# The convolutions' operand laid out by token and batch, four batches side by side

## Chip, cores and metric

The kernel runs on one core of a Trainium2 chip. The metric is the device time of one execution in microseconds. The engines are named as in the profile: PE (TensorE, its products), PEld (its weight loads), DVE (VectorE), ACT (ScalarE), POOL (GpSimd) and SP (SyncE, which issues most DMAs).

## What is computed

The input x is (4, 512, 16, 32) in float32: four batches, 512 tokens, 512 channels. Four layers follow one another, each `x = x + layer(_gn(x))`; `_gn` normalizes each batch over 32 groups of 16 tokens with all their channels.

The first layer is a mixture of eight experts, two of them taken for each token. The other three are convolutions:

```python
x_flat = x.reshape(b, l, h * d).transpose(0, 2, 1)
outs = [_causal_dwconv(x_flat, w) for w in (w3, w7, w15)]
y = jnp.concatenate(outs, axis=1)
y = y.reshape(b, h, n_scales * d, l).transpose(0, 3, 1, 2)
return jnp.einsum('blhm,dm->blhd', y, w_mix)
```

Each channel is filtered along the tokens with a causal filter of 3, 7 and 15 taps, and each of the 16 heads mixes 96 of the 1536 filtered channels into its 32 outputs.

## The kernel before

`experts_part` (to line 1043) computes the mixture with PE at full width, its products `gate_ps`, `up_ps` (line 1020) and `y_ps` (lines 1007, 1010) reading 512 contiguous words. `conv_part` (from line 1047) computes the three convolution layers, and the change lies in it alone.

**Layout.** A token is 4p + q, with q the quarter. `stream` holds the residual: for each group j of 32 channels, 128 partitions (four quarters x 32 channels) and 512 columns, batch after batch, 128 places p each. A filter and the mix are folded into 128 x 128 matrices, one for each number of places back, a, so a head is a sum of products `matrix(a) @ operand shifted by a places`.

**Operand.** The products read the normalized stream from `split` (line 1067), in two parts, a rounded high part and the low remainder. Its layout is [partition, group, part, pair of batches, LEAD + 128 places, 2 batches]: the two batches of a pair lie side by side at each place, and four places of zeros lead each pair. So a shift by a places is a start 2a words earlier, for both batches (`moving`, line 1159). A task for one pair (`pair` 0 or 1) reads one run of 256 words, a task for all four batches (`pair` None) two runs of 256. `shared` and `single` (lines 1071, 1072) have the same layout; they hold upper halves of `split`'s partitions put together for the last shift of a unit.

**Tasks.** A layer has 22 tasks (`LAYER_ORDER`, line 94): heads 11, 12 and 6 for pair 0 and then for pair 1, ten heads for all four batches, and heads 3, 4 and 5 for pair 0 and then pair 1. A head has three units (scale, group); a unit of scale 15, 7 or 3 has four, two or one shifts, with three products each (lines 1594, 1595, 1598), and a head ends with three products from `shared` (lines 1605 to 1607) and two from `single` (1613, 1614). All add up in one PSUM bank of `head_ps`, of which there are five.

**Order around the operand.** For each piece (a group, for one pair or for all batches; 22 a layer, `PIECES`, line 100) DVE normalizes `stream` into `scaled` (line 1376 in the first layer, lines 1386 and 1388 in the others), ACT copies it into the high part of `split` (`high`, line 1279), and DVE subtracts to get the low part (`low`, line 1396). Both write with a step, as `scaled` lies batch after batch: every second word. There are two `scaled` buffers. POOL copies into `shared` (`share`, line 1235) and `single` (`tail`, lines 1246 and 1249). PE waits for `high_ok` ahead of a group's first product and for `low_ok` ahead of the first that reads the low part. When a head is done, DVE adds it to `stream` (`add`, line 1405), reading `head_ps` with a step of two words, since the bank's columns lie as the operand's. For the next layer ACT squares `stream` (line 1286), DVE reduces sums (lines 1413, 1418), and PE totals them (line 1568). The order on each engine is written out by hand. SP loads the matrices into `ring` (lines 1170 to 1190), each head's after the tasks whose places it takes.

Of the kernel before, what the change touches and what calls it, by code (L numbers as in the profile page):

```python
# [7 lines left out]
P = 128  # L8
BATCH, SEQ, D, F, E = 4, 512, 512, 1024, 8
# [19 lines left out]
GROUPS = D // HD  # L29
# [4 lines left out]
PAIR = 2  # L34
LEAD = 4
# [14 lines left out]
def head_units(h):  # L50

    return [divmod(3 * h + m, GROUPS) for m in range(3)]
# [13 lines left out]
def head_single(h):  # L66

    return next(m for m in range(3) if m not in head_shared(h))
# [66 lines left out]
SLOTS = 5  # L135
SINGLES = 3
# [19 lines left out]
def slot_free(l, i):  # L156

    tile, pair = SHARES[i]
    first = l * LAYER_TASKS + share_first(i)
    return max((n + 1 for n, (_, h, part) in enumerate(TASKS[:first])  # L160
                if TILE_SLOT[head_tile(h)] == TILE_SLOT[tile] and same_batches(part, pair)), default=None)


BANKS = 5
SCALED = 2
# [881 lines left out]
def conv_part(nc, block, lasting_ctx, acc, out, filters, lasting):  # L1047
    f32, f32r = mybir.dt.float32, mybir.dt.float32r
    ALU, ACT, AX = mybir.AluOpType, mybir.ActivationFunctionType, mybir.AxisListType
# [7 lines left out]
    with ExitStack() as ctx:  # L1057
        def sb(name, shape, dt=f32):
            return ctx.enter_context(nc.sbuf_tensor(name, shape, dt))

        def ps(name, shape):
            return ctx.enter_context(nc.psum_tensor(name, shape, f32))

        def sem(name):
            return lasting_ctx.enter_context(nc.semaphore(name))

        split = sb("split", [P, GROUPS, 2, PAIR, LEAD + P, PAIR], f32r)
        stream = sb("stream", [P, GROUPS, COLS])
        rowed = sb("rowed", [P, BATCH, QUARTERS, D])
        ring = sb("ring", [P, RING * 2 * P], f32r)  # L1070
        shared = sb("shared", [P, SLOTS, 2, PAIR, LEAD + P, PAIR], f32r)
        single = sb("single", [P, SINGLES, PAIR, LEAD + P, PAIR], f32r)
        scaled = [sb(f"scaled{i}", [P, COLS]) for i in range(SCALED)]
        squares = rowed[:, 0:PAIR].rearrange("p b q n -> p (b q) n")[:, 0:SQUARES]
        partial = [sb(f"partial{i}", [P, 2, SPANS]) for i in range(2)]
# [16 lines left out]
        head_ps = [ps(f"head_ps{i}", [P, COLS]) for i in range(BANKS)]  # L1092

        rows_in = [sem(f"rows_in{b}") for b in range(BATCH)]
        split_zeroed = sem("split_zeroed")
# [12 lines left out]
        high_ok = sem("high_ok")  # L1108
        low_ok = sem("low_ok")
        head_done = sem("head_done")  # L1110
        summed = sem("summed")
# [8 lines left out]
        def columns(pair):  # L1120

            return slice(0, COLS) if pair is None else slice(pair * COLS // 2, (pair + 1) * COLS // 2)
# [14 lines left out]
        def by_span(t):  # L1137

            return t.rearrange("p (g f) -> p g f", f=SPAN)

        def split_of(j, part, pair):

            if pair is None:
                return split[:, j, part, :, LEAD:LEAD + P, :].rearrange("p a n c -> p a c n")
            return split[:, j, part, pair, LEAD:LEAD + P, :].rearrange("p n c -> p c n")

        def by_batch(t, pair):

            if pair is None:
                return t.rearrange("p (a c n) -> p a c n", a=PAIR, n=P)  # L1150
            return t.rearrange("p (c n) -> p c n", n=P)

        def by_token(t, pair):

            if pair is None:
                return t.rearrange("p (a n c) -> p a c n", a=PAIR, n=P)
            return t.rearrange("p (n c) -> p c n", n=P)

        def moving(t, pair, back):

            if pair is None:
                return t[:, :, LEAD - back:LEAD - back + P, :].rearrange("p a n c -> p a (n c)")
            return t[:, pair, LEAD - back:LEAD - back + P, :].rearrange("p n c -> p (n c)")

        @block.sync
        def _(sp):
# [51 lines left out]
        @block.gpsimd  # L1218
        def _(pool):
            def both_parts(t, pair):  # L1220

                if pair is None:
                    return t[:, :, :, LEAD:LEAD + P, :].rearrange("p v a n c -> p v a (n c)")
                return t[:, :, pair, LEAD:LEAD + P, :].rearrange("p v n c -> p v (n c)")

            def share(l, i):
                tile, pair = SHARES[i]
                slot = TILE_SLOT[tile]
                piece = l * len(PIECES) + max(PIECE_OF[j, pair] for j in (2 * tile, 2 * tile + 1)) + 1
                pool.wait_ge(high_ok, piece)  # L1230
                pool.wait_ge(low_ok, piece)
                if slot_free(l, i) is not None:
                    pool.wait_ge(head_done, slot_free(l, i))
                for half, j in ((1, 2 * tile), (0, 2 * tile + 1)):
                    nc.gpsimd.tensor_copy(both_parts(shared[half * P // 2:(half + 1) * P // 2, slot], pair),  # L1235
                                          both_parts(split[P // 2:P, j], pair).bitcast(f32)).then_inc(shared_ok, 1)

            def tail(n):
                l, h, pair = TASKS[n]
                at = SINGLE_SLOT[h]  # L1240
                j = head_units(h)[head_single(h)][1]
                piece = l * len(PIECES) + PIECE_OF[j, pair] + 1
                pool.wait_ge(high_ok, piece)
                if single_free(n) is not None:
                    pool.wait_ge(head_done, single_free(n))
                nc.gpsimd.tensor_copy(moving(single[P // 2:P, at], pair, 0),
                                      moving(split[P // 2:P, j, 0], pair, 0).bitcast(f32)).then_inc(single_ok, 1)
                pool.wait_ge(low_ok, piece)
                nc.gpsimd.tensor_copy(moving(single[0:P // 2, at], pair, 0),
                                      moving(split[P // 2:P, j, 1], pair, 0).bitcast(f32)).then_inc(single_ok, 1)  # L1250

            for l in range(LAYERS):
                for n in range(LAYER_TASKS):
                    if n == 0:
                        tail(l * LAYER_TASKS)
                    for i in range(len(SHARES)):
                        if share_first(i) == n:
                            share(l, i)
                    if n:
                        tail(l * LAYER_TASKS + n)  # L1260

        @block.scalar
        def _(act):
# [9 lines left out]
            def high(l, i):  # L1273
                j, pair = PIECES[i]
                n = l * len(PIECES) + i
                if l:
                    act.wait_ge(head_done, last_use(l - 1, i) + 1)
                act.wait_ge(normed, n + 1)
                nc.scalar.activation(split_of(j, 0, pair), by_batch(scaled[n % SCALED][:, columns(pair)], pair), ACT.Copy).then_inc(high_ok, 1)

            def square(n):
                l, h, pair = TASKS[n]
# [53 lines left out]
        def _(dve):  # L1336
# [53 lines left out]
            def low(l, i):  # L1390
                j, pair = PIECES[i]
                n = l * len(PIECES) + i
                if l:
                    dve.wait_ge(head_done, last_use(l - 1, i) + 1)
                dve.wait_ge(high_ok, n + 1)
                nc.vector.tensor_tensor(split_of(j, 1, pair), by_batch(scaled[n % SCALED][:, columns(pair)], pair),  # L1396
                                        split_of(j, 0, pair).bitcast(f32), ALU.subtract).then_inc(low_ok, 1)

            def add(n):
                l, h, pair = TASKS[n]  # L1400
                dve.wait_ge(head_done, n + 1)
                if l == 0:
                    dve.wait_ge(streamed, PIECE_OF[h, pair] + 1)
                x = by_batch(stream[:, h, columns(pair)], pair)
                nc.vector.tensor_tensor(x, x, by_token(head_ps[n % BANKS][:, columns(pair)], pair), ALU.add).then_inc(summed, 1)  # L1405

            def reduce(r, last_task, heads, pair):

# [31 lines left out]
                dve.wait_ge(stat_step, at + STAT_STEPS)  # L1440

            lane_sums(0)
            nc.vector.memset(split[:, :, :, :, 0:LEAD, :].rearrange("p j v a n c -> p (j v a) (n c)").bitcast(f32), 0.0).then_inc(split_zeroed, 1)
            lane_centre(0)
            nc.vector.memset(shared[:, :, :, :, 0:LEAD, :].rearrange("p j v a n c -> p (j v a) (n c)").bitcast(f32), 0.0).then_inc(split_zeroed, 1)
            nc.vector.memset(single[:, :, :, 0:LEAD, :].rearrange("p j a n c -> p (j a) (n c)").bitcast(f32), 0.0).then_inc(split_zeroed, 1)
            lane_sums(1)
            lane_centre(1)
            lane_scale(0)
# [22 lines left out]
            for l in range(1, LAYERS):  # L1472
                base = (l - 1) * LAYER_TASKS
                part = PARTS * (l - 1)
# [44 lines left out]
        def _(pe):  # L1519
# [51 lines left out]
            def head(n):  # L1571

                l, h, pair = TASKS[n]
# [3 lines left out]
                pe.wait_ge(ring_in[h], 16 * RING_COUNT[i])  # L1577
                if n >= BANKS:
                    pe.wait_ge(summed, n - BANKS + 1)
                place = head_ps[n % BANKS][:, columns(pair)]  # L1580
                if pair is None:
                    place = place.rearrange("p (a n) -> p a n", a=PAIR)
                at = RING_PLACE[h]
                for u, (s, j, count) in enumerate(head_parts(h)):
                    if u:
# [15 lines left out]
                a = head_parts(h)[head_shared(h)[0]][2]  # L1601
# [7 lines left out]
                a = head_parts(h)[head_single(h)][2]  # L1609
# [88 lines left out]
```

## Time and profile before

| | |
|---|---|
| median of three runs | 1033.63 us (1033.0 to 1034.07) |
| span of the profiled execution | 1033.0 us |
| instructions of the profiled execution | 14467 |

The profile shows one execution. Line numbers (L1594) are those of the kernel. In a timeline each row has its start and its duration in us, the engine, the line, the operation, `out<-in`, the shape and a count; in brackets stands the idle time of the engine ahead of it and what ended it. Groups by shape list the count, the busy time, the mean duration of one in ns, and the idle time ahead of them with its releasers. PE's products are pipelined, so durations overlap, and the distance of two starts tells the pace. Windows give each engine's busy time in a stretch, with the number of instructions, the clock that TensorE was granted as a share of full speed (PEclk), and the DMA share.

### The profile page before, as it was taken

The numbers are of one execution on the slowest core, as the hardware profiler recorded it, in microseconds if no ns is written. First come the engines' busy times: TensorE is split into PE (matmuls) and PEld (weight loads), VectorE is DVE, ScalarE is ACT, GpSimd is POOL, SyncE is SP. The second block draws the span as 40 slices with busy tenths as digits, with TensorE's granted clock in tenths as the row PEclk, the third lists the DMA queues.
The fourth block names the chain that finished last, engine by engine and source line by source line (L and its number), as shares of the span: only waits on it lengthen the run. The fifth ranks groups of instructions, "written<-read, shape, count | busy, mean of one in ns | idle before, by whom it ended". The sixth has DMA issues, their size and how long they took to land.

```text
span 1033.0 us, 14467 instructions
## 1 busy us (share of the span) xinstructions
PE 992.5 (96%) x5077; PEld 829.1 (80%) x5078; DVE 498.2 (48%) x660; ACT 323.2 (31%) x437; POOL 255.8 (25%) x359
## 2 busy tenths in 40 slices
PE   4989999999999999999999999968999999999998
PEld 3568888888888888888887888857988898889787
DVE  6763263145136246116337155146733896489411
ACT  2613252144144144125235244122511222122223
POOL 1011112121112112111212111112534245424531
PEclk9999999999999999999999999998999999999999
DMA  9576118934971994981893994975467747674668
GB/s 371 234 263 206 22 30 334 392 107 180 393 259 28 397 393 128 409 303 28 335 389 129 396 376 138 406 222 169 143 204 169 219 143 203 165 223 144 192 152 226
DMA packets 98786, 238.12 MB, mean 231 GB/s; under 512 B 10048, under 2 KB 64576, under 8 KB 83840
## 3 DMA queue, kind: packets, MB, share of 16 engines
q1 hardware_dynamic: 90528, 214.54, 57.6%
q0 software_dynamic: 8080, 23.07, 9.5%
q8 instruction: 20, 0.33, 0.1%
q14 instruction: 14, 0.11, 0.0%
q10 hardware_dynamic: 144, 0.07, 0.0%
HBM read 129.91 MB, written 111.94 MB: 234 GB/s over the span
## 4 chain that ended last, share of the span: by engine, by line
PE 75%; DMA 8%; DVE 6%; issue 5%; SPq 4%; ACT 1%; POOL 0%; ACTq 0%; DVEq 0%; POOLq 0%
PE gate_ps L1020 15%; PE up_ps L1020 15%; PE y_ps L1007 10%; PE head_ps L1598 6%; PE head_ps L1594 6%; PE head_ps L1595 6%; PE y_ps L1010 5%; DMA w_raw<-in_w13T 4%; PE hT_ps L1032 2%; SPq L460 2%; DMA ring<-filters 1%; PE xT_ps L997 1%; DMA rowed<-acc 1%; PE head_ps L1613 1%; PE head_ps L1614 1%
## 5 line engine op out<-in xcount | busy, mean ns | idle before, releaser
L1020 PE MATMUL gate_ps<-front 128*128 128x512 f32 x560 | 176.4, 396 | 2.2 <-DVE xT_lo L867 1.5
L1020 PE MATMUL up_ps<-front 128*128 128x512 f32 x560 | 173.2, 390 | 0.0
L1594 PE MATMUL head_ps<-split,ring 128*128 128x256 f32 (+1 forms) x459 | 158.9, 346 | 4.0 <-DMA ring<-filters 2.4
L1598 PE MATMUL head_ps<-split,ring 128*128 128x256 f32 (+1 forms) x459 | 155.3, 338 | 2.2 <-DVE split L1396 2.2
L1595 PE MATMUL head_ps<-split,ring 128*128 128x256 f32 (+1 forms) x459 | 153.8, 335 | 0.0
L882 DVE TENSOR_TENSOR hidden<-silu,up_ps 128x1024 f32<-128x1024 f32 x35 | 42.7, 1221 | 228.7 <-ACT silu L641 228.7
L1020 PEld LDWEIGHTS up_ps<-front 128*128 128x128 f32 x560 | 105.4, 188 | 22.3
L1020 PEld LDWEIGHTS gate_ps<-front 128*128 128x128 f32 x560 | 102.6, 189 | 22.8 <-DVE front L831 1.8
L528 POOL DMA_INDIRECT acc<-y_row,put x35 | 67.4, 1927 | 214.4 <-ACT y_row L629 214.4
L641 ACT ACTIVATE silu<-gate_ps 128x1024 f32<-128x1024 f32 x35 | 35.9, 1024 | 267.5 <-PE up_ps L1020 267.5
L1007 PE MATMUL y_ps<-w_hi,hT_hi 128*128 128x512 f32 x280 | 112.2, 401 | 1.2 <-ACT hT_hi L623 1.2
L1007 PE MATMUL y_ps<-w_lo,hT_hi 128*128 128x512 f32 x280 | 109.3, 391 | 0.0
L1594 PEld LDWEIGHTS head_ps<-split,ring 128*128 128x128 f32 x459 | 87.0, 190 | 14.5 <-DMA ring<-filters 3.3
L1598 PEld LDWEIGHTS head_ps<-split,ring 128*128 128x128 f32 x459 | 86.9, 189 | 13.7 <-DVE split L1396 3.8
L1595 PEld LDWEIGHTS head_ps<-split,ring 128*128 128x128 f32 x459 | 87.2, 190 | 9.0
L872 DVE TENSOR_TENSOR hT_lo<-hT_ps,hT_hi 128x1024 fp32r<-128x1024 f32 x35 | 42.8, 1222 | 106.5 <-ACT hT_hi L623 101.6
L1405 DVE TENSOR_TENSOR stream<-stream,head_ps 128x256 f32<-128x256 f32 (+1 forms) x66 | 34.4, 536 | 116.3 <-PE head_ps L1614 116.2
L1235 POOL CAST shared<-split 64x1024 fp32r<-64x1024 f32 (+1 forms) x60 | 59.6, 994 | 114.9 <-issue 42.2
L1020 PE MATMUL gate_ps<-front,xT_lo 128*128 128x512 f32 x280 | 86.7, 391 | 0.0
L1020 PE MATMUL up_ps<-front,xT_lo 128*128 128x512 f32 x280 | 86.6, 391 | 0.0
L831 DVE TENSOR_TENSOR front<-w_raw,front 128x2048 fp32r<-128x2048 f32 x32 | 72.1, 2288 | 11.1 <-ACT front L594 10.9
L1010 PE MATMUL y_ps<-w_hi,hT_lo 128*128 128x512 f32 x280 | 69.3, 390 | 0.0
(198 smaller groups left out, 1435.1 us busy)
## 6 DMA issues: line engine op xcount, KB each, us to landing
filters<-rows SPq DMA_DIRECT2D x56, 1568.0 KB
w_raw<-in_w13T SPq DMA_DIRECT2D x32, 1024.0 KB, 16.4
ring<-filters SPq DMA_DIRECT2D x15, 1536.0 KB, 6.6
w_raw<-in_w2T SPq DMA_DIRECT2D x16, 1024.0 KB, 6.0
ring<-filters SPq DMA_DIRECT2D x144, 64.0 KB, 4.1
ring<-filters SPq DMA_DIRECT2D x12, 768.0 KB, 4.8
ring<-filters SPq DMA_DIRECT2D x15, 384.0 KB, 3.7
ring<-filters SPq DMA_DIRECT2D x9, 512.0 KB, 4.0
```

Source lines behind the costliest of these rows:

```text
L528: pool.indirect_dma_start(out=acc[:, :], out_offset=bass.IndirectOffsetOnAxis(put[:, 0:1].bitcast(u32), 0), in_=y_row[:, :], in_offset=Non ...
L641: nc.scalar.activation(silu[:, :].rearrange("p (a n) -> p a n", a=2), gate_ps[:, :, :], ACT.Silu).then_inc(silu_ok, 1)
L831: nc.vector.tensor_tensor(w13_lo[:, k], w13_raw[:, k], w13_hi[:, k].bitcast(f32), ALU.subtract).then_inc(w13_ok, 1)
L872: nc.vector.tensor_tensor(hT_lo[:, :, :], hT_ps[:, :, :], hT_hi[:, :, :].bitcast(f32), ALU.subtract).then_inc(hT_ok, 1)
L882: nc.vector.tensor_tensor(hidden[:, :].rearrange("p (a n) -> p a n", a=2), silu[:, :].rearrange("p (a n) -> p a n", a=2), up_ps[:, :, :], ...
L1007: nc.tensor.matmul(y_ps[:, :], hT_hi[:, k, :], b[:, k, :], start=(k == 0 and b is w2_hi), stop=False)
L1010: last = nc.tensor.matmul(y_ps[:, :], hT_lo[:, k, :], w2_hi[:, k, :], start=False, stop=(k == KF - 1))
L1020: last = nc.tensor.matmul(o[:, n, :], a[:, k, :], b[:, k, t, n * 512:(n + 1) * 512], start=(k == 0 and a is xT_hi and b is w13_hi), stop=( ...
L1235: nc.gpsimd.tensor_copy(both_parts(shared[half * P // 2:(half + 1) * P // 2, slot], pair), both_parts(split[P // 2:P, j], pair).bitcast(f3 ...
L1594: nc.tensor.matmul(place, kernel_hi, x_hi, start=(u == 0 and a == 0), stop=False)
L1595: nc.tensor.matmul(place, kernel_lo, x_hi, start=False, stop=False)
L1598: nc.tensor.matmul(place, kernel_hi, x_lo, start=False, stop=False)
```

## The change

`split`, `shared` and `single` become [.., LEAD + 128 places, 4 batches]: at each place the four batches lie side by side. A shift by a places is now a start 4a words earlier. A task for all batches reads one run of 512 words; a task for a pair reads two words of every four, 128 times. The copies of ACT and DVE write (and DVE reads) every fourth word, where they had every second. The columns of `head_ps` follow the operand: for all batches DVE's addition reads every fourth word of PSUM; for a pair the product's result still lies two by two. POOL's copies move 512 words in one run for all batches, and two of every four for a pair. Tasks, order, waits and DMAs stay as they are.

```diff
--- before.py
+++ after.py
...
         def sem(name):
-        split = sb("split", [P, GROUPS, 2, PAIR, LEAD + P, PAIR], f32r)
+        split = sb("split", [P, GROUPS, 2, LEAD + P, BATCH], f32r)
-        shared = sb("shared", [P, SLOTS, 2, PAIR, LEAD + P, PAIR], f32r)
-        single = sb("single", [P, SINGLES, PAIR, LEAD + P, PAIR], f32r)
+        shared = sb("shared", [P, SLOTS, 2, LEAD + P, BATCH], f32r)
+        single = sb("single", [P, SINGLES, LEAD + P, BATCH], f32r)
...
+        def of_pair(pair):
+            return slice(0, BATCH) if pair is None else slice(PAIR * pair, PAIR * (pair + 1))
         def split_of(j, part, pair):
-            if pair is None:
-                return split[:, j, part, :, LEAD:LEAD + P, :].rearrange("p a n c -> p a c n")
-            return split[:, j, part, pair, LEAD:LEAD + P, :].rearrange("p n c -> p c n")
-        def by_batch(t, pair):
-            if pair is None:
-                return t.rearrange("p (a c n) -> p a c n", a=PAIR, n=P)
+            return split[:, j, part, LEAD:LEAD + P, of_pair(pair)].rearrange("p n c -> p c n")
+        def by_batch(t):
-        def by_token(t, pair):
-            if pair is None:
-                return t.rearrange("p (a n c) -> p a c n", a=PAIR, n=P)
+        def by_token(t):
         def moving(t, pair, back):
-            if pair is None:
-                return t[:, :, LEAD - back:LEAD - back + P, :].rearrange("p a n c -> p a (n c)")
-            return t[:, pair, LEAD - back:LEAD - back + P, :].rearrange("p n c -> p (n c)")
+            return t[:, LEAD - back:LEAD - back + P, of_pair(pair)]
         def _(sp):
...
         def _(pool):
             def both_parts(t, pair):
-                if pair is None:
-                    return t[:, :, :, LEAD:LEAD + P, :].rearrange("p v a n c -> p v a (n c)")
-                return t[:, :, pair, LEAD:LEAD + P, :].rearrange("p v n c -> p v (n c)")
+                return t[:, :, LEAD:LEAD + P, of_pair(pair)]
             def share(l, i):
...
-                nc.scalar.activation(split_of(j, 0, pair), by_batch(scaled[n % SCALED][:, columns(pair)], pair), ACT.Copy).then_inc(high_ok, 1)
+                nc.scalar.activation(split_of(j, 0, pair), by_batch(scaled[n % SCALED][:, columns(pair)]), ACT.Copy).then_inc(high_ok, 1)
             def square(n):
...
-                nc.vector.tensor_tensor(split_of(j, 1, pair), by_batch(scaled[n % SCALED][:, columns(pair)], pair),
+                nc.vector.tensor_tensor(split_of(j, 1, pair), by_batch(scaled[n % SCALED][:, columns(pair)]),
             def add(n):
...
-                x = by_batch(stream[:, h, columns(pair)], pair)
-                nc.vector.tensor_tensor(x, x, by_token(head_ps[n % BANKS][:, columns(pair)], pair), ALU.add).then_inc(summed, 1)
+                x = by_batch(stream[:, h, columns(pair)])
+                nc.vector.tensor_tensor(x, x, by_token(head_ps[n % BANKS][:, columns(pair)]), ALU.add).then_inc(summed, 1)
             def reduce(r, last_task, heads, pair):
...
-            nc.vector.memset(split[:, :, :, :, 0:LEAD, :].rearrange("p j v a n c -> p (j v a) (n c)").bitcast(f32), 0.0).then_inc(split_zeroed, 1)
+            nc.vector.memset(split[:, :, :, 0:LEAD, :].rearrange("p j v n c -> p (j v) (n c)").bitcast(f32), 0.0).then_inc(split_zeroed, 1)
-            nc.vector.memset(shared[:, :, :, :, 0:LEAD, :].rearrange("p j v a n c -> p (j v a) (n c)").bitcast(f32), 0.0).then_inc(split_zeroed, 1)
-            nc.vector.memset(single[:, :, :, 0:LEAD, :].rearrange("p j a n c -> p (j a) (n c)").bitcast(f32), 0.0).then_inc(split_zeroed, 1)
+            nc.vector.memset(shared[:, :, :, 0:LEAD, :].rearrange("p j v n c -> p (j v) (n c)").bitcast(f32), 0.0).then_inc(split_zeroed, 1)
+            nc.vector.memset(single[:, :, 0:LEAD, :].rearrange("p j n c -> p j (n c)").bitcast(f32), 0.0).then_inc(split_zeroed, 1)
...
-                place = head_ps[n % BANKS][:, columns(pair)]
-                if pair is None:
-                    place = place.rearrange("p (a n) -> p a n", a=PAIR)
+                place = head_ps[n % BANKS][:, columns(pair)].rearrange("p (n c) -> p n c", n=P)
```

## Rows read from the trace of the kernel before

**Rows 1.** Page, busy time of each engine

```profile
PE 992.5 (96%) x5077; PEld 829.1 (80%) x5078; DVE 498.2 (48%) x660; ACT 323.2 (31%) x437; POOL 255.8 (25%) x359
```

**Rows 2.** Windows: experts, convolutions, layer change (twice), full products; columns in the first line

```profile
core 0: us, PE busy (x) PEld busy (x) DVE busy (x) ACT busy (x) POOL busy (x), PEclk, DMA share, GB/s
60.00:680.00 620.00, 617.93 (x2937) 514.34 (x2938) 252.62 (x217) 210.08 (x197) 113.29 (x139) 1.00 0.69 255
705.00:1033.00 328.00, 315.44 (x1847) 273.64 (x1845) 190.78 (x305) 82.37 (x194) 130.66 (x188) 1.00 0.63 177
811.60:826.00 14.40, 13.36 (x106) 12.62 (x105) 13.45 (x36) 4.12 (x11) 3.41 (x7) 1.00 0.69 202
826.00:843.00 17.00, 17.00 (x145) 16.99 (x143) 16.45 (x31) 4.67 (x9) 9.09 (x14) 1.00 0.39 122
843.00:905.00 62.00, 61.21 (x264) 49.20 (x263) 36.10 (x37) 12.23 (x22) 29.14 (x36) 1.00 0.66 181
```

**Rows 3.** Groups by shape, PE: count | busy us, mean ns | idle before us

```profile
L1594 PE MATMUL head_ps<-split,ring 128*128 128x512 f32 x213 | 86.6, 406 | 1.2 <-DMA ring<-filters 1.2
L1594 PE MATMUL head_ps<-split,ring 128*128 128x256 f32 x246 | 72.3, 294 | 2.9 <-ACT split L1279 1.6 <-DMA ring<-filters 1.3
L1605 PE MATMUL head_ps<-shared,ring 128*128 128x512 f32 x30 | 11.8, 395 | 0.0
L1605 PE MATMUL head_ps<-shared,ring 128*128 128x256 f32 x36 | 10.5, 291 | 0.0
```

**Rows 4.** Timeline of PE, 850 to 862 us, first and 53rd product (start us, us)

```profile
849.72 0.40 PE L1594 MATMUL head_ps<-split,ring 128*128 128x512 f32 x1
...
861.91 0.40 PE L1598 MATMUL head_ps<-split,ring 128*128 128x512 f32 x1
```

**Rows 5.** Timeline of PE, 830 to 836 us, first and 52nd product

```profile
829.82 0.29 PE L1598 MATMUL head_ps<-split,ring 128*128 128x256 f32 x1
...
835.89 0.28 PE L1595 MATMUL head_ps<-split,ring 128*128 128x256 f32 x1
```

**Rows 6.** Chain of waits in order of time, experts (start us, us, what)

```profile
444.02 3.65 PE y_ps L1007 x16
447.67 1.82 PE y_ps L1010 x8
```

**Rows 7.** Groups by shape, copies and additions of ACT, DVE and POOL

```profile
L1279 ACT ACTIVATE split<-scaled 128x512 fp32r<-128x512 f32 x30 | 20.4, 680 | 42.9 <-DVE scaled L1388 39.9 <-DVE scaled L1376 2.9
L1279 ACT ACTIVATE split<-scaled 128x256 fp32r<-128x256 f32 x36 | 15.7, 436 | 28.7 <-DVE scaled L1388 25.2 <-DVE scaled L1376 3.4
L1271 ACT ACTIVATE stream<-turn_ps 128x512 f32<-128x512 f32 x10 | 5.9, 589 | 7.8 <-PE turn_ps L1544 7.8
L1271 ACT ACTIVATE stream<-turn_ps 128x256 f32<-128x256 f32 x12 | 4.5, 378 | 8.1 <-PE turn_ps L1544 8.1
L1405 DVE TENSOR_TENSOR stream<-stream,head_ps 128x512 f32<-128x512 f32 x30 | 20.4, 685 | 102.5 <-PE head_ps L1614 102.5
L1405 DVE TENSOR_TENSOR stream<-stream,head_ps 128x256 f32<-128x256 f32 x36 | 14.0, 412 | 13.7 <-PE head_ps L1614 13.7
L1246 POOL CAST single<-split 64x512 fp32r<-64x512 f32 x30 | 20.6, 686 | 20.5 <-PE head_ps L1614 19.2
L1246 POOL CAST single<-split 64x256 fp32r<-64x256 f32 x36 | 16.7, 464 | 52.5 <-ACT split L1279 28.6 <-PE head_ps L1614 22.6
```

**Rows 8.** Timeline of DVE, a subtract into the operand and the one behind

```profile
843.32 0.69 DVE L1396 TENSOR_TENSOR split<-scaled,split 128x512 fp32r<-128x512 f32 x1
844.04 0.69 DVE L1386 TENSOR_TENSOR scaled<-stream,mean_c 128x512 f32<-128x512 f32 x1
```

**Rows 9.** Timeline of PE, waits at a layer change

```profile
824.48 0.38 PE L1598 MATMUL head_ps<-split,ring 128*128 128x256 f32 x1 [0.32 <-DVE split L1396]
...
843.98 0.50 PE L1594 MATMUL head_ps<-split,ring 128*128 128x512 f32 x1 [0.79 <-DMA ring<-filters]
...
844.55 0.39 PE L1598 MATMUL head_ps<-split,ring 128*128 128x512 f32 x1
```

## The prediction

> **What bounds the kernel now.** I read the page first: PE is busy 992.5 of 1033.0 us [rows 1]. The stretches by stage come next. They show that the convolutions run from about 705 us to the end at a granted clock of 1.00 with PE busy 315.4 of 328.0 us, while DVE has 190.8, POOL 130.7 and ACT 82.4 [rows 2]. So in this stage the end is set by the sum of PE's products, and a change of pace per product goes straight into the time. There is one exception. Where one layer passes into the next, DVE is busy 13.45 of 14.4 us and then 16.45 of 17.0 us [rows 2], and PE has its only waits there.
>
> The groups by shape give the counts [rows 3]: lines 1594, 1595 and 1598 have 213 products of 512 columns and 246 of 256 each, lines 1605, 1606, 1607, 1613 and 1614 have 30 and 36 each. That makes 3 x 213 + 5 x 30 = 789 full products and 3 x 246 + 5 x 36 = 918 pair products. Their mean durations overlap and are no pace, so I take paces from starts:
> - A full product here, two runs of 256: 52 steps from 849.72 to 861.91 us, 0.2344 us each [rows 4].
> - A pair product here, one run of 256: 51 steps from 829.82 to 835.89 us, 0.1190 us each [rows 5].
> - One run of 512 words, in the experts' products: 16 in 3.65 us, 0.2281 us each, and 8 in 1.82 us [rows 6].
>
> The second run thus costs about 6.3 ns. That is little, but it says that PE's stream of words has no slack at this pace: one break in 512 words is not absorbed.
>
> **The change part by part.** The sum is made against the profiled execution, whose span is 1033.0 us; the median of the runs is 1033.63, so 0.6 us lie around it, and I start from 1033.6.
>
> *Full products read one run.* 789 x (0.2344 - 0.2281) = -5.0 us, all of it on PE, the bound. The ends: 0, if the 6.3 ns are not the second run's, and 789 x 0.0069 = -5.4 us with the pace of the eight (0.2275).
>
> *Pair products read two words of every four.* This is the term that decides, and the trace has no such operand. The lower end is 0: the product stays at 0.1190 us. The upper end is the only break that the trace prices: 127 breaks more at 6.3 ns each, 0.80 us a product, +734 us. In between lies the nearest comparison, which is by the stretch of memory that an operand sweeps. The 256 words now lie spread over 2048 bytes, exactly those that a full product sweeps. What do the rows show of sweeping? PE's contiguous 512 words are 2048 bytes in 0.2281 us, 9.0 bytes a ns, or 9.4 on the 256 words that the full product has more than the pair (1024 bytes in 0.109 us). ACT's copy to the operand writes every other word: (680 - 436) / 256 = 0.953 ns for 8 bytes, 8.4 bytes a ns, where its contiguous copy takes (589 - 378) / 256 = 0.824 ns a word [rows 7]; that is 16% more. So leaving words out is no longer free for ACT, although it does nothing else. DVE, at (685 - 412) / 256 = 1.07 ns a word [rows 7], sweeps 7.5 bytes a ns with every other word and loses nothing: its step-two subtract takes 0.69 us, as does the contiguous one behind it [rows 8]. No row sweeps faster than 9.4 bytes a ns; a pair product that stayed at 0.119 us would have to sweep 2048 bytes in about 0.107 us, 19 a ns. I therefore take the pair product at the pace of one full run, 0.2281 us: 918 x (0.2281 - 0.1190) = +100.2 us. By ACT's 8.4 bytes a ns it would be 0.244 + 0.012 us, +126 us.
>
> *Copies to the operand (lines 1279, 1396) step by 16 bytes, not 8.* At 8.4 to 9.4 bytes a ns a word takes 1.70 to 1.90 ns; I take 1.78. DVE's subtract grows by 256 x (1.78 - 1.07) = 0.18 us for a pair and 0.36 for a full piece, ACT's copy by 256 x (1.78 - 0.95) = 0.21 and 0.42. The lower end is nothing, as the step of two cost DVE nothing. If pairs take twice as long, PE's six early pair tasks of a layer (twice 41 + 41 + 23 products, 210) need 48 us instead of 25, and DVE's work hides there; what remains in the open is the first copy and the first subtract of each of three layers, 3 x 0.4 = +1.2 us. PE's waits on filters, 1.2 + 1.3 us in all [rows 3], and the late one on DVE, 0.32 us in the second layer [rows 9] and once more in the third, mostly find cover in the longer pair stretch: I take -2.5 us of some 3.1. Together -1.3. If pairs stay fast, that cover is gone; this is the first rival.
>
> *DVE's additions (line 1405) read PSUM by 16 bytes instead of 8.* 0 to 0.38 us each; I take 0, since the step of two costs nothing against contiguous reads; DVE waits 102.5 us ahead of the full ones [rows 7].
>
> *POOL's copies.* Full ones become one run, pair ones two of four: at (686 - 464) / 256 = 0.87 ns a word [rows 7] two of four sweep 9.2 bytes a ns, so by 8.4 a pair copy grows by 0 to 0.02 us. POOL has 9.09 us of work in 17.0 [rows 2]; nothing. The zeroing on DVE writes as many words as before. No DMA, wait or order on a queue changes.
>
> Sum: 1033.6 - 5.0 + 100.2 - 1.3 = **1127.5 us**.
>
> **A rule weighed against the rows.** The rows show a step of 8 bytes free for DVE [rows 8] and 16% dearer per word for ACT [rows 7]. The Trainium skill, page "Advanced Engine Details and Errata", section "Memory Cachelines", says that SBUF has lines of 16 bytes, that two hits on a line are enough to hide its latency, and that a new line at each access costs. DVE's row agrees, ACT's only nearly. By that rule pair products, two words to a line, would stay at 0.119 us and the copies, one word to a line, would pay; that is the first rival, and its sum is 1035.0 instead of 1127.5.
>
> **The rivals.**
> *First: pairs read at full pace, single words pay.* For it: DVE's row at step two. Against it: ACT's. PE's lead at the layer change is then gone. DVE has hardly a gap from 811.6 to 843 us [rows 2], so 12 pair subtracts (0.18 each) and 3 full ones (0.36) put the subtract of 843.32 us [rows 8] 3.2 us later. PE takes its result at 844.55 us [rows 9], 0.5 us behind its end, so it loses 2.7 us, in two layer changes 5.4; the first layer, where each piece has one DVE step less, about 1. Time: 1033.6 - 5.0 + 6.4 = 1035.0 us, at the edge of what a measurement of this kernel can tell from no change (0.2%, 2.1 us).
>
> *Second, the other side: nobody pays.* Its place is the 789 full products, its price 6.3 ns each. It decides as long as a pair product grows by less than 5.0 / 918 = 5.4 ns and DVE's subtracts by little. For it: DVE's step of two is free. Time 1033.6 - 5.0 = 1028.6 us.
>
> *Third: every break costs its full 6.3 ns.* For it: that break is the only one priced. Against it: the priced break jumps over 32 bytes, the new ones over 8. Time about 1760 us.
>
> *Fourth: the change doesn't do what it says*, because the 6.3 ns belong to something else in this stage, and pairs stay free: 1033.6 us. Against it: pair products, one run in the same stage, carry 12 ns over 256 columns at 2.4 GHz, near the experts' 15 over 512, so the stage by itself adds nothing.
>
> **How the numbers follow.** The forecast has 0.50, the first rival 0.22 (0.03 faster, 0.10 same, 0.09 slower), the second 0.18, the third 0.07, the fourth 0.03. Faster 0.03 + 0.18 = 0.21, same 0.10 + 0.03 = 0.13, slower 0.50 + 0.09 + 0.07 = 0.66. The forecast's own range goes from 1075 us, a pair product halfway between 0.119 and 0.228, to 1154 us, ACT's sweep. The range over the cases goes down to 1027 us, below the second rival, and up to 1154; it leaves out the third rival and the forecast's upper tail.
>
> **What would show each step.** Full products at starts 0.228 us apart in the 512 stretch; pair products at 0.228 us apart in the early tasks, with lines 1594 to 1614 at 256 columns growing from some 0.28 to about 0.39 us and PE still busy throughout; line 1396 without POOL beside it at 0.60 us for a pair and 1.05 for a full piece, line 1279 at 0.65 and 1.1; line 1405 unchanged. Pair starts still 0.119 us apart would make the forecast wrong; PE's waits on line 1396 then tell between the first two rivals.

## The result and the profile after

The changed kernel takes 1122.67 us (median of four runs, 1121.94 to 1122.95), the kernel before 1033.85 beside it: a ratio of 1.086 [1.084, 1.0879]. The profiled execution took 1121.94 us and has a span of 1120.3, 87.3 more than before.

The groups by shape of the changed kernel, PE; its lines 1586, 1587 and 1590 were 1594, 1595 and 1598, its 1597 and 1606 were 1605 and 1614 (count | busy us, mean ns | idle before):

```profile
L1586 PE MATMUL head_ps<-split,ring 128*128 128x256 f32 x246 | 105.1, 427 | 1.4 <-ACT split L1273 1.4
L1586 PE MATMUL head_ps<-split,ring 128*128 128x512 f32 x213 | 85.9, 403 | 0.0
L1597 PE MATMUL head_ps<-shared,ring 128*128 128x256 f32 x36 | 15.4, 427 | 0.0
```

Against [rows 3] the pair products went from 294 and 291 to 427 ns, the full ones from 406 to 403. The paces are read from starts in PE's timeline of the same kernel, first a pair task, then a full stretch:

```profile
879.76 0.42 PE L1586 MATMUL head_ps<-split,ring 128*128 128x256 f32 x1
...
886.84 0.43 PE L1606 MATMUL head_ps<-single,ring 128*128 128x256 f32 x1
...
892.59 0.40 PE L1587 MATMUL head_ps<-split,ring 128*128 128x512 f32 x1
...
934.00 0.40 PE L1590 MATMUL head_ps<-split,ring 128*128 128x512 f32 x1
```

31 steps in 7.08 us are 0.2284 us a pair product, against 0.1190 [rows 5]; 179 steps in 41.41 us are 0.2313 a full one, against 0.2344 [rows 4]. A pair product now takes the time of a full one for half its columns.

Added up over the whole stage, from each product's start to the next, pair products hold 213.2 us (before 123.9) and full ones 184.7 (before 187.0). That is +89.3 and -2.3, 87.0 of the 87.3 us. PE still sets the end. In the windows (columns as in [rows 2]) it is busy 408.9 of 415.3 us, as before 315.4 of 328.0:

```profile
705.00:1120.30 415.30, 408.89 (x1848) 353.44 (x1847) 206.42 (x304) 102.35 (x194) 134.75 (x188) 0.99 0.49 138
```

What PE waited for, in us in all, times, and the longest. First the kernel before, its waits on `head_ps` from 705 us to the end, then all that the changed kernel shows for `head_ps`:

```profile
PE head_ps L1594 <- DMA ring<-filters: 2.4, 4, 0.8
PE head_ps L1598 <- DVE split L1396: 2.2, 5, 1.1
...
PE head_ps L1594 <- ACT split L1279: 1.2, 2, 0.8
```

```profile
PE head_ps L1586 <- ACT split L1273: 1.4, 2, 0.7
```

The waits on filters and on DVE are gone; the longer pair stretches cover them. The copies did become dearer. DVE's and ACT's timelines of the changed kernel show a pair and a full piece of lines 1390 and 1273 (before 1396 and 1279), and the groups by shape the addition, line 1399:

```profile
842.31 0.62 DVE L1390 TENSOR_TENSOR split<-scaled,split 128x256 fp32r<-128x256 f32 x1
873.46 1.08 DVE L1390 TENSOR_TENSOR split<-scaled,split 128x512 fp32r<-128x512 f32 x1
...
863.76 0.66 ACT L1273 ACTIVATE split<-scaled 128x256 fp32r<-128x256 f32 x1 [1.11 <-DVE scaled L1382]
873.64 1.14 ACT L1273 ACTIVATE split<-scaled 128x512 fp32r<-128x512 f32 x1 [1.73 <-DVE scaled L1382]
```

```profile
L1399 DVE TENSOR_TENSOR stream<-stream,head_ps 128x512 f32<-128x512 f32 x30 | 20.4, 684 | 116.3 <-PE head_ps L1606 116.3
```

A full subtract takes 1.08 us where it took 0.69 [rows 8], a full copy 1.14 where the mean was 0.68 [rows 7]; the addition stands at 684 ns, 685 before [rows 7]. These subtracts ran without POOL beside them; the mean of all full ones, some of them beside POOL, went from 951 to 1280 ns.

### The profile page after: what moved, and what is told of

The parts are those of the page before. It is cut to its first block, busy times and chain, and to the rows that moved or that the text cites. A ratio compares the mean times of both kernels' runs of the same rounds, so it can differ in the third digit from the quotient of the medians.

```text
span 1120.3 us, 14467 instructions
## 1 busy us (share of the span) xinstructions
PE 1086.3 (97%) x5077; PEld 909.5 (81%) x5078; DVE 515.0 (46%) x660; ACT 343.7 (31%) x437; POOL 260.2 (23%) x359
## 4 chain that ended last, share of the span: by engine, by line
PE 78%; DMA 11%; DVE 5%; SPq 3%; ACT 1%; issue 1%; ACTq 0%; POOLq 0%; DVEq 0%
PE gate_ps L1020 12%; PE up_ps L1020 12%; DMA w_raw<-in_w13T 9%; PE head_ps L1586 9%; PE head_ps L1590 9%; PE head_ps L1587 9%; PE y_ps L1007 8%; PE y_ps L1010 4%; SPq L460 3%; PE hT_ps L1032 2%; PE head_ps L1606 1%; PE head_ps L1598 1%; PE head_ps L1597 1%; PE head_ps L1599 1%; PE head_ps L1605 1%
## 5 line engine op out<-in xcount | busy, mean ns | idle before, releaser
L1586 PE MATMUL head_ps<-split,ring 128*128 128x256 f32 (+1 forms) x459 | 191.0, 416 | 1.4 <-ACT split L1273 1.4
L1590 PE MATMUL head_ps<-split,ring 128*128 128x256 f32 (+1 forms) x459 | 187.7, 409 | 0.0
L1587 PE MATMUL head_ps<-split,ring 128*128 128x256 f32 (+1 forms) x459 | 187.3, 408 | 0.0
L1586 PEld LDWEIGHTS head_ps<-split,ring 128*128 128x128 f32 x459 | 92.0, 200 | 15.0 <-issue 2.1
L1590 PEld LDWEIGHTS head_ps<-split,ring 128*128 128x128 f32 x459 | 92.2, 201 | 14.1
L1587 PEld LDWEIGHTS head_ps<-split,ring 128*128 128x128 f32 x459 | 92.2, 201 | 13.0
L1273 ACT ACTIVATE split<-scaled 128x256 fp32r<-128x256 f32 (+1 forms) x66 | 57.8, 875 | 72.5 <-DVE scaled L1382 66.3
```

The source lines that it names most:

```text
L1586: nc.tensor.matmul(place, kernel_hi, x_hi, start=(u == 0 and a == 0), stop=False)
L1587: nc.tensor.matmul(place, kernel_lo, x_hi, start=False, stop=False)
L1590: nc.tensor.matmul(place, kernel_hi, x_lo, start=False, stop=False)
```

## The experiments

Where an operand is called constant, the products read a buffer of equal numbers in place of the stream, so their heads' sums are not the layer's; the waits stay. Experiments four to six are one execution each, and only times inside their traces are used. Run beside them, the kernel before had medians of 1033.26 (experiments one to three) and 1033.06 us (the last two).

**One: the pair products alone.** The kernel before; only its pair products read two words of every four.

```diff
+        constant = sb("constant", [P, LEAD + P, BATCH], f32r)
...
+            def read(t, pair, back):
+                if pair is None:
+                    return moving(t, pair, back)
+                return constant[:, LEAD - back:LEAD - back + P, PAIR * pair:PAIR * (pair + 1)]
```

> The kernel before, with one part of the change alone: the pair products read two words of every four, from a constant buffer of the new layout; copies, additions and full products stay as before (so the heads of a pair are summed from constants). Theory (the pair products' own pace is the whole loss): pair starts 0.2285 us apart, 918 x 0.1095 = +100.5 us, less some 11 us of PE's waits and cold products that the longer stretch covers, so 1123 us, plus 2.3 us that the full products gain in the changed kernel and not here: 1125 us. Rival (the slower copies carry part of the loss): clearly below 1120 us.

Measured: 1122.64 us (1122.43 to 1126.42), ratio 1.0873 [1.0846, 1.09]. The change of PE's operand by itself makes the whole loss, within the 2.8 us of the interval. The copies' new steps, which this kernel doesn't have, cost nothing that this can tell while pairs are slow. By starts its pair products hold 212.9 us and its full ones 186.5, in the changed kernel 213.2 and 184.7. The 2.3 us by which it was expected to lie above the changed kernel don't show in the time.

**Two: the copies without slow pairs.** The changed kernel, copies by four words and all, but pairs read one constant run of 256.

```diff
+        constant = sb("constant", [P, LEAD + P, PAIR], f32r)
...
+            def read(t, pair, back):
+                if pair is None:
+                    return moving(t, pair, back)
+                return constant[:, LEAD - back:LEAD - back + P, :]
```

> The changed kernel, but the pair products read one run of 256 words from a constant buffer (so the heads of a pair are summed from constants); copies step by four words and full products read one run, as in the changed kernel. This is the prediction's first rival made real. If the copies' higher price comes into the open once pairs are fast: PE waits for the subtract at the layer changes, 1033.9 - 2.3 + 6.4 = about 1038 us. If the copies stay hidden: 1031.5 us. Pair starts 0.119 us apart in both.

Measured: 1045.52 us (1042.36 to 1046.52), ratio 1.0106 [1.0081, 1.0131]. That is more than the 1038 us expected for copies in the open, and far from the 1031.5 for hidden ones: the cover is what hides the copies. PE's waits of this kernel from 700 us on (us in all, times, longest; line 1391 is the subtract, 1274 the copy, 1244 POOL's), and its timeline around the longest:

```profile
PE head_ps L1598 <- DVE split L1391: 6.0, 9, 1.8
PE head_ps L1594 <- ACT split L1274: 2.8, 4, 0.7
...
PE head_ps L1613 <- POOL single L1244: 1.8, 2, 1.1
```

```profile
850.14 0.50 PE L1598 MATMUL head_ps<-split,ring 128*128 128x512 f32 x1 [1.80 <-DVE split L1391]
...
852.12 0.63 PE L1594 MATMUL head_ps<-split,ring 128*128 128x512 f32 x1
852.54 0.63 PE L1595 MATMUL head_ps<-split,ring 128*128 128x512 f32 x1
```

In this execution, which took 1046.42 us, PE is busy 8.61 of 11.6 us from 840 to 851.6 us, this wait included. Then follows a granted clock of 0.50 (windows, 851.6 to 855 us), the level of 1.2 GHz, and the products start 0.42 us apart.

**Three: the full products alone.** The kernel before; its full products read one constant run of 512.

```diff
+            def read(t, pair, back):
+                if pair is not None:
+                    return moving(t, pair, back)
+                return constant[:, LEAD - back:LEAD - back + P, :].rearrange("p n c -> p (n c)")
```

> The kernel before, with the full products alone reading one run of 512 words, from a constant buffer (so the heads of all batches are summed from constants); everything else as before. By the prediction's term: full starts 0.228 us apart, 5.0 us faster, 1028.9 us. By the changed kernel's trace: starts 0.231 us apart, some 2.3 us faster, 1031.5 us.

Measured: 1032.69 us (1030.23 to 1035.85, twelve runs), ratio 0.9991 [0.9979, 1.0004]: between 2.2 us gained and 0.4 lost. The -5.0 us of the prediction is excluded, and the 2.3 us of the changed kernel's starts lie at the edge. By its own starts the full products hold 186.0 us, against 187.0 in the kernel before. Kernel two stands 12.8 us above this one (the intervals are 2.6 and 1.3 us wide on either side), which is the price of the copies without cover.

**Four: products by themselves.** Groups of 24 products on `split` follow the last task, each group with another way to lay out the 256 words.

```diff
+            x = flat[:, 0:512].rearrange("p (n c) -> p n c", c=4)[:, :, 0:2]
+            for i in range(24):
+                nc.tensor.matmul(into(x.shape), weights(i), x, start=True, stop=True)
...
+            x = flat[:, 2:514].rearrange("p (n c) -> p n c", c=8)[:, :, 0:4]
+            for i in range(24):
+                nc.tensor.matmul(into(x.shape), weights(i), x, start=True, stop=True)
```

> The kernel before, with 14 groups of 24 products behind its last transposition, when the other engines are nearly idle; each group reads the operand's memory in another pattern, and nothing uses the sums. Us from start to start. Sweep theory (the price is the stretch from first to last word, some 9 bytes a ns): 2 of 4 0.228, 2 of 6 0.34, 2 of 8 0.45, 2 of 16 0.88, 4 of 8 and 8 of 16 and 16 of 32 all 0.228, 1 of 2 0.228, 1 of 4 0.45. Break theory (each of the 127 breaks costs 0.86 ns wherever it goes): 2 of 4, 2 of 6, 2 of 8, 2 of 16 all 0.228, 4 of 8 0.173, 8 of 16 0.146, 16 of 32 0.132, 1 of 2 and 1 of 4 0.34. Piece theory (each aligned piece of 16 bytes that is touched costs 1.7 ns, whatever lies between): 2 of 4 to 2 of 16 all 0.228, 4 of 8 and wider 0.119, but 4 of 8 from word 2 again 0.228, 1 of 2 0.228, 1 of 4 0.44. One run of 512: 0.228 if the other engines' traffic makes the 0.231 of the changed kernel, 0.231 if not; two runs 0.233; one run of 256 0.119.

PE's timeline of this kernel, in which each group is one row; the pace is the distance to the next row's start, by 24. In order: one run of 512 (its last 21 products), two runs of 256, one run of 256, and then so many words of every so many: 2 of 4 (the view ends before its last product), 2 of 6, 2 of 8, 2 of 16, 4 of 8, 4 of 8 begun at word 2, 8 of 16; the last two rows are 1 of 4 and one run of 256 again:

```profile
1026.68 4.94 PE L1674 MATMUL head_ps<-split,ring 128*128 128x512 f32 x21
1031.46 5.68 PE L1677 MATMUL head_ps<-split,ring 128*128 128x512 f32 x24
1036.98 3.04 PE L1680 MATMUL head_ps<-split,ring 128*128 128x256 f32 x24
1039.86 5.38 PE L1683 MATMUL head_ps<-split,ring 128*128 128x256 f32 x23
1045.28 5.62 PE L1686 MATMUL head_ps<-split,ring 128*128 128x256 f32 x24
1050.72 5.78 PE L1689 MATMUL head_ps<-split,ring 128*128 128x256 f32 x24
1056.32 6.04 PE L1692 MATMUL head_ps<-split,ring 128*128 128x256 f32 x24
1062.18 3.02 PE L1695 MATMUL head_ps<-split,ring 128*128 128x256 f32 x24
1065.03 5.68 PE L1698 MATMUL head_ps<-split,ring 128*128 128x256 f32 x24
1070.53 3.06 PE L1701 MATMUL head_ps<-split,ring 128*128 128x256 f32 x24
...
1081.76 5.78 PE L1710 MATMUL head_ps<-split,ring 128*128 128x256 f32 x24
1087.36 3.06 PE L1713 MATMUL head_ps<-split,ring 128*128 128x256 f32 x24
```

- One run of 256 takes (1039.86 - 1036.98) / 24 = 0.120 us, 2 of 4 (1045.28 - 1039.86) / 24 = 0.226.
- 2 of 8 sweeps twice the stretch of 2 of 4 and takes 0.233; 2 of 16 sweeps four times as much and takes 0.244. The stretch is not what costs.
- 4 of 8 sweeps the same 2048 bytes as 2 of 4 and takes 0.119. So the stretch is not it, and neither are the breaks, as 63 of them cost nothing.
- The same 4 of 8, begun two words later, takes 0.229. Number of words, stretch and breaks are the same; only the place of the rows against 16 bytes differs.
- 1 of 4 touches 256 pieces of 16 bytes, one run 64. It takes (1087.36 - 1081.76) / 24 = 0.233, so a price of 1.7 ns for each touched piece, by which 0.44 was expected, falls.

Of the groups not shown, 16 of 32 takes 0.122 us and 1 of 2 takes 0.226.

**Five: between the ends.** The word theory, made from the last two points: a word that is read in a whole aligned piece of four (16 bytes) costs 0.42 ns, any other 0.84. Its rival: one bad row puts the whole product into a slow mode.

```diff
+            x = flat[:, 0:344].rearrange("p (n c) -> p n c", c=8)[:, :, 0:6]
+            for i in range(24):
+                nc.tensor.matmul(into(x.shape), weights(i), x, start=True, stop=True)
+            x = flat[:, 2:514].rearrange("p (n c) -> p n c", c=16)[:, :, 0:8]
...
```

> The kernel before with 11 more groups of 24 products behind its last transposition; nothing uses the sums. The first probe spoke against the stretch (2 of 8 and 2 of 16 hardly dearer than 2 of 4), against a price for each break (4 of 8 free) and against one for each touched piece of 16 bytes (1 of 4 at 0.233 us, not 0.44). Word theory: a word that comes in a whole aligned piece of four takes 0.417 ns, every other word 0.84. Mode theory: a product with any broken row takes 0.84 ns for all its words. Us from start to start: one run from word 0 0.120, from word 1 and from word 2 0.121 to 0.122 by either; 6 of 8 (43 rows, 258 words) 0.156 by words, 0.229 by mode; 8 of 16 from word 2 0.173 by words, 0.227 by mode; 4 of 8 from word 1 and 2 of 4 from word 1 0.227 by either; 4 of 32 0.12 to 0.13; 2 of 8 0.233 and 2 of 4 0.227 again; 1 of 8 0.24 to 0.25.

PE's timeline of this kernel: 6 of 8 (258 words, a third of them outside whole pieces), 8 of 16 begun at word 2 (half of them), 4 of 8 begun at word 1:

```profile
1035.89 3.84 PE L1683 MATMUL head_ps<-split,ring 128*128 128x258 f32 x24
1039.56 4.25 PE L1686 MATMUL head_ps<-split,ring 128*128 128x256 f32 x24
1043.64 5.68 PE L1689 MATMUL head_ps<-split,ring 128*128 128x256 f32 x24
1049.11 5.64 PE L1692 MATMUL head_ps<-split,ring 128*128 128x256 f32 x24
```

0.153, 0.170 and 0.228 us. The word theory gives 0.120 + 86 x 0.00042 = 0.156, 0.120 + 128 x 0.00042 = 0.174 and 0.120 + 256 x 0.00042 = 0.228. The slow mode, which gives 0.228 for each, falls. A price for each touched piece would give the same three times as the word theory; it is 1 of 4 in experiment four that speaks against it. Of the groups not shown, one run begun at word 1 or 2 takes 0.123 and 0.117 us, so the start of a long run does not matter; 4 of 32 takes 0.128, 2 of 8 again 0.233, and 1 of 8 takes 0.218.

**Six: copies by themselves.** 256 words copied by ACT and subtracted by DVE after the last task, four times for each way of writing and of reading.

```diff
+            x = to[:, 0:1024].rearrange("p (n c) -> p n c", c=4)[:, :, 0]
+            for i in range(4):
+                if 8 + i:
+                    dve.wait_ge(probed[0], 8 + i)
+                nc.vector.tensor_tensor(x, plain(scaled[0], x.shape), plain(scaled[1], x.shape), ALU.subtract).then_inc(probed[0], 1)
```

> The kernel before with 14 groups of four subtracts on DVE behind its last addition and 14 groups of four copies on ACT behind its last store, 256 words each, into or out of the operand's memory in another pattern; nothing uses them. Durations of one in us. Piece theory (each piece of 16 bytes that is touched costs 1.82 ns, whatever lies between): DVE writing one run, 1 of 2, 2 of 4, 2 of 8 and 2 of 16 all 0.42, 1 of 4 and 1 of 8 0.60 to 0.63; ACT 0.38 to 0.44 for the first five and 0.65 for the last two. Sweep theory, as in the prediction (8.4 to 9.4 bytes a ns): 1 of 8 and 2 of 16 about 1.1 on both, 2 of 8 0.65. Reading in the same patterns: the same as writing.

DVE's timeline of this kernel, writing one run, 1 of 2, 1 of 4, 1 of 8, 2 of 4 (four instructions in a row; the next row's start closes it):

```profile
1025.84 1.80 DVE L1606 TENSOR_TENSOR split<-scaled 128x256 fp32r<-128x256 f32 x4
1027.67 1.81 DVE L1611 TENSOR_TENSOR split<-scaled 128x256 fp32r<-128x256 f32 x4
1029.52 2.55 DVE L1616 TENSOR_TENSOR split<-scaled 128x256 fp32r<-128x256 f32 x4
1032.10 2.59 DVE L1621 TENSOR_TENSOR split<-scaled 128x256 fp32r<-128x256 f32 x4
1034.73 1.81 DVE L1626 TENSOR_TENSOR split<-scaled 128x256 fp32r<-128x256 f32 x4
```

ACT's, writing 1 of 4 and 1 of 8:

```profile
1030.62 2.75 ACT L1356 ACTIVATE split<-scaled 128x256 fp32r<-128x256 f32 x4
1033.40 2.75 ACT L1361 ACTIVATE split<-scaled 128x256 fp32r<-128x256 f32 x4
```

One word in every 16 bytes costs DVE (2.58 - 1.85) / 4 = 0.18 us for 256 words, one in every 32 bytes the same: 0.195. ACT too takes 2.75 us at either distance, and 1.76 for one run. Reading in these steps costs what writing does, on both. Two words in 16 bytes cost DVE nothing. Here too it is not the stretch that counts. ACT's copy takes 416 ns with one run, 432 with 1 of 2 and 434 with 2 of 4 (groups by shape). DVE follows, and ACT within 0.02 us, the rule of the Trainium skill that the prediction weighed ("Advanced Engine Details and Errata", section "Memory Cachelines"): two hits on a line of 16 bytes are enough. TensorE's operand doesn't: 2 of 4 has two hits on each line and takes 0.226 us for 0.120.

**Seven and eight: the same in the kernel.** The kernel before, its pair products reading 64 constant rows of four words, eight words apart, so the stretch of the change; then the same rows begun at word 2.

```diff
+                return constant[:, LEAD - back:LEAD - back + P // 2, 0:BATCH]
```

```diff
+                return constant[:, :, :].rearrange("p n c -> p (n c)")[:, 8 * (LEAD - back) + 2:8 * (LEAD - back) + 2 + 4 * P].rearrange("p (n c) -> p n c", c=8)[:, :, 0:BATCH]
```

> The kernel before; the pair products read from a constant buffer 64 rows of four words, eight words apart, each row a whole aligned piece of 16 bytes (the heads of a pair are summed from constants); all else as before. The stretch is 2048 bytes as in the changed kernel, the breaks are 63 instead of 127. Word theory: pair starts 0.118 to 0.120 us apart, the time that of the kernel before, 1033 us within 2. Stretch theory (the prediction's): 0.228 us and 1122 us. A price for each break: 0.173 us and about 1080 us.

> The same with each row of four words begun at word 2 of a piece, so that it takes half of two pieces; rows, breaks and stretch are those of the kernel beside it. Word theory: every word is now outside a whole piece, pair starts 0.229 us apart, 1122 to 1125 us. Stretch and break theories: the same as the kernel beside it, whatever that is.

Measured: aligned 1032.71 us (1030.69 to 1037.73), ratio 0.9999 [0.9981, 1.0016]; shifted 1125.64 (1122.1 to 1127.33), ratio 1.09 [1.0862, 1.0938]. PE's timeline of the two, first and last of a row of products:

```profile
828.95 0.28 PE L1608 MATMUL head_ps<-constant,ring 128*128 128x256 f32 x1
...
831.08 0.28 PE L1608 MATMUL head_ps<-constant,ring 128*128 128x256 f32 x1
```

```profile
831.71 0.43 PE L1608 MATMUL head_ps<-constant,ring 128*128 128x256 f32 x1
...
834.22 0.42 PE L1608 MATMUL head_ps<-constant,ring 128*128 128x256 f32 x1
```

18 steps in 2.13 us are 0.118 us each, 11 in 2.51 are 0.228. Two words of shift are worth some 93 us.

## Why the prediction came out, and where it was wrong

**What bounds the kernel** held: PE's starts account for 87.0 of the 87.3 us, +100.5 by the pair products' pace, -11.2 by waits that it now covers and -2.3 by full products.

**Pair products.** Predicted 918 x 0.1091 = +100.2 us, measured 918 x (0.2285 - 0.1190) = +100.5 (0.2285 is the step in the pair task above, 7.084 / 31). The number is right and its reason is not; that it came out is luck. The prediction took the price from the stretch of 2048 bytes that the operand sweeps, by PE's 9.0 to 9.4 bytes a ns. Experiment four shows that the stretch costs next to nothing, from 2 of 4 to 2 of 16 some 0.02 us. What costs is that no pair of words fills an aligned piece of 16 bytes, so that every word takes 0.84 ns instead of 0.42. With two words of every four, 256 words at 0.84 are as long as 512 at 0.42, and so the two reasons give one time here. They part at 2 of 8 (stretch 0.456 us, measured 0.233) and at 4 of 8 (stretch 0.228, measured 0.119). The first rival's condition, that two words to a line are enough for PE, is what the runs refuted; the third's, that breaks are paid, fell with 4 of 8. The mean durations came out at 0.42 us where 0.39 was forecast.

**Full products.** Predicted -5.0 us, measured -2.3 by starts and -0.9 [-2.2, +0.4] in experiment three. The step that failed is the comparison with the experts' products: it put all of the 6.3 ns down to the second run. Experiment four's groups run with DVE, ACT and POOL idle; there two runs take 5.52 / 24 = 0.2300 us and one run of 512 4.78 / 21 = 0.2276, so the second run costs 2.4 ns. With one run the stage still shows 0.2313. The prediction had argued from the pair products that the stage by itself adds nothing. So the fourth rival, which had 0.03, was right about more than half of this term.

**Copies.** Sizes as forecast: 0.62 and 1.08 us on DVE (0.60 and 1.05), 0.66 and 1.14 on ACT (0.65 and 1.1). They too were forecast from the stretch, 8.4 to 9.4 bytes a ns, by which 1 of 8 would add over twice what 1 of 4 adds; experiment six refutes it. The 0.13 ns a word by which ACT spoke against the first rival compared a copy out of SBUF with one out of PSUM; in experiment six, both out of SBUF, it is (432 - 416) / 256 = 0.06. That they lie beside PE's work is shown by experiment one, and that this rests on the slow pairs by experiment two. Their price without cover was mis-sized: the first rival had 6.4 us, measured are 12.8 (experiment two against three). The rival counted the delay of DVE at two layer changes; the trace of experiment two adds waits on ACT and POOL and the stretch at half clock behind the 1.80 us wait. How the 12.8 us divide among them is not measured.

**Covered waits.** Predicted -1.3 us net with the copies, measured -11.2: what pair starts hold beyond 918 times the pace fell from 14.6 to 3.4 us, 9.9 to 1.0 of it in starts over 0.15 us late. The step that failed here is the reading that PE has its only waits where one layer passes into the next. It added up a few named rows, 3.1 us, where the waits on `head_ps` alone come to 5.8 us after 705 us in the trace of before. Of the 9.9 us, 3.4 lie in the first convolution layer, with the two longest of all in PE's timeline of before:

```profile
709.40 0.39 PE L1598 MATMUL head_ps<-split,ring 128*128 128x256 f32 x1 [1.09 <-DVE split L1396]
...
717.67 0.38 PE L1527 MATMUL stat_ps<-lane_dev,group_mean 128*128 128x2 f32 x2 [1.48 <-DVE lane_dev L1351]
```

It also left out products that are slow without a wait in that view, such as the first of a head (2.0 us in all before, 1.2 after). Against the forecast the term of covered waits and copies is 9.9 us lower, the full products' 2.7 higher and the pairs' 0.3; the span grew by 87.3 us where 93.9 were forecast, and the median lies 4.8 us below the forecast.

**Additions and POOL** put nothing on the path. The addition stands at 684 ns; POOL's pair copy (line 1240, before 1246) grew by the groups' means from 464 to 496 ns and its other one (line 1243, before 1249) from 460 to 511, 0.03 and 0.05 us where at most 0.02 was forecast. No wait of PE's in the changed kernel names them.

**The range** has two small slips: by the prediction's own terms the halfway point is 1077 us and ACT's sweep 1153, not 1075 and 1154.

What stays open: where the 3.7 ns come from by which one run of 512 is slower in the convolutions than in the quiet stretch behind them (there the DMA share is 0.05 as well, against 0.49 in the convolutions; yet the experts' products keep 0.2281 us [rows 6] beside a share of 0.69 [rows 2]); and why 2 of 16 takes 0.244 us where the word theory gives 0.228, and 1 of 8 only 0.218.

## What to carry to other kernels

For a moving operand of TensorE in float32 words, count the words that stand in whole aligned pieces of 16 bytes; each other word takes twice as long at full clock, nearly whatever the steps between the pieces (2 of 16 costs 0.02 us more than 2 of 4). Other types were not run. A layout that puts n operands side by side is free for a product that takes whole aligned fours of them, and costs double for one that takes two. When a forecast fits, vary what its reason names (here the stretch) before carrying the reason on.

## What the runs showed of the hardware

A pair product with two words of every four doesn't slow down any more when the clock halves. The windows of the changed kernel show a granted clock of 0.57 from 727.4 to 734.2 us, the lower level of 1.2 GHz for most of it, behind a stretch (from 706.9 us) in which PE was busy 19.67 of 20.50 us at 0.98; yet PE's timeline holds its pace through the stretch and past it. The window, and then the timeline:

```profile
727.40:734.20 6.80, 6.11 (x28) 5.55 (x27) 2.87 (x7) 2.70 (x7) 0.00 (x0) 0.57 0.00 0
```

```profile
731.21 0.41 PE L1587 MATMUL head_ps<-split,ring 128*128 128x256 f32 x1
...
732.82 0.42 PE L1590 MATMUL head_ps<-split,ring 128*128 128x256 f32 x1
...
734.03 0.42 PE L1586 MATMUL head_ps<-split,ring 128*128 128x256 f32 x1
734.26 0.42 PE L1587 MATMUL head_ps<-split,ring 128*128 128x256 f32 x1
```

Seven steps in 1.61 us are 0.230, and 0.23 again at full clock. In the kernel before, the same products at a granted clock of 0.50 (694 to 703.5 us) took 0.214, where 0.119 is their pace at full clock:

```profile
701.69 0.41 PE L1594 MATMUL head_ps<-split,ring 128*128 128x256 f32 x1
...
702.76 0.41 PE L1598 MATMUL head_ps<-split,ring 128*128 128x256 f32 x1
```

That fits a price set by the operand's supply and not by the products' clock; more than that no run here shows.
